# The deform strip's work reordered, and each convolution issued in two pieces

## The edit

The offset convolution of the next strip is issued in two parts (taps 0 to 4, and 5 to 8) after taps 0 and 1, instead of three after taps 1 to 3, and its turn after tap 3 instead of 4. Each ordinary convolution is issued as two halves after two successive taps (2 and 3, 6 and 7) instead of whole (after 5, and after 8). The last filter product of a strip stands behind the first transposes of the next strip, and the strip's output is evicted and stored by ScalarE in the next strip. ScalarE copies the taps two strips ahead at tap 7 instead of one strip ahead at tap 0, and evicts the second convolution's shared sum at tap 8 of its own strip instead of tap 1 of the next. VectorE writes the positions after tap 4 instead of 5, with the mixes and combines at other taps. The load of the taps' window stands ahead of the table's transfers in its queue.

```diff
@@ -1484,16 +1484,16 @@
                     sp.sem_inc(spare, 1)
                     src = rows_of(y1, 2 * c + s // 4, u, 1) if second else rows_of(d["x1"], 2 * c + s // 4, u, 0)
                     sp.dma_start(window(conv_x[:, e], u), src).then_inc(conv_ld[e], 16)
+                if tables or s + 2 < STRIPS:
+                    sp.wait_ge(win_free, STRIPS * n + s + 1)
+                    sp.sem_inc(spare, 1)
+                    load_taps(n + 1 if s + 2 >= STRIPS else n, (s + 2) % STRIPS)
                 if tables:
                     if s == 0:
                         for q in range(2):
                             load_table(n, q)
                     for q in TABLE_STRIPS[s]:
                         store_table(n, q)
-                if tables or s + 2 < STRIPS:
-                    sp.wait_ge(win_free, STRIPS * n + s + 1)
-                    sp.sem_inc(spare, 1)
-                    load_taps(n + 1 if s + 2 >= STRIPS else n, (s + 2) % STRIPS)
 
             def load_table(n, q):
                 sp.wait_ge(tab_s, STRIPS * n + q + 1)
@@ -1532,10 +1532,10 @@
                 if part == 0:
                     pe.wait_ge(taps_s, st + 1)
                     pe.wait_ge(off_s, st + 1)
-                for t in range(3 * part, 3 * part + 3):
+                for t in range(5 * part, min(5 * part + 5, K)):
                     ins = nc.tensor.matmul(ps_off[:], w_off[:, t], taps[:, j, t % 3, t // 3 * W:(t // 3 + ROWS) * W],
                                            start=(t == 0), stop=(t == 8))
-                if part == 2:
+                if part == 1:
                     ins.then_inc(off_ps, 1)
 
             def turn_offsets(st):
@@ -1546,16 +1546,19 @@
                     ins = nc.tensor.transpose(ps_f[:, q * 2 * K:(q + 1) * 2 * K], off[:, q * 128:(q + 1) * 128], ident[0:2 * K, 0:2 * K])
                 ins.then_inc(f_ps, 1)
 
-            def conv(ci, e, second):
-
-                pe.wait_ge(mixed_s, ci + 3)
-                pe.wait_ge(y_s, ci + 1)
+            def conv(ci, e, second, half):
+
+                if half == 0:
+                    pe.wait_ge(mixed_s, ci + 3)
+                    pe.wait_ge(y_s, ci + 1)
                 wide = w2 if second else w1
-                for m, w in enumerate((wide[:, 0:3], w_plus[:, int(second)], w_minus[:, int(second)], wide[:, 6:9])):
+                filters = (wide[:, 0:3], w_plus[:, int(second)], w_minus[:, int(second)], wide[:, 6:9])
+                for m in (2 * half, 2 * half + 1):
                     for x in range(3):
-                        ins = nc.tensor.matmul(ps_y[:, m], w[:, x], mixed[:, e, m, :, x:x + W],
+                        ins = nc.tensor.matmul(ps_y[:, m], filters[m][:, x], mixed[:, e, m, :, x:x + W],
                                                start=(x == 0), stop=(x == 2))
-                ins.then_inc(y_ps, 1)
+                if half == 1:
+                    ins.then_inc(y_ps, 1)
 
             def turn_table(n, q):
 
@@ -1568,7 +1571,7 @@
             def slot(n, c, s, second, tables):
                 st, j = STRIPS * n + s, s % 2
 
-                def weigh(k):
+                def weigh(st, j, k):
                     pe.wait_ge(t_read, K * st + k + 3)
                     if k == 0:
                         pe.wait_ge(dcn_s, st + 2)
@@ -1581,24 +1584,27 @@
                         ins = nc.tensor.transpose(ps_t[:, (K * j + k) % 2, t * 128:(t + 1) * 128], samp[:, (K * j + k) % 3, t], ident[:])
                     ins.then_inc(t_ps, 1)
                     if k:
-                        weigh(k - 1)
+                        weigh(st, j, k - 1)
+                    elif s:
+                        weigh(st - 1, 1 - j, K - 1)
                     if not last(s, tables):
-                        if 1 <= k <= 3:
-                            offsets(st + 1, 1 - j, k - 1)
-                        if k == 4:
+                        if k < 2:
+                            offsets(st + 1, 1 - j, k)
+                        if k == 3:
                             turn_offsets(st + 1)
                     if tables:
-                        if k == 3 and len(TABLE_STRIPS[s]) > 0:
+                        if k == 4 and len(TABLE_STRIPS[s]) > 0:
                             turn_table(n, TABLE_STRIPS[s][0])
                         if k == 7 and len(TABLE_STRIPS[s]) > 1:
                             turn_table(n, TABLE_STRIPS[s][1])
-                    if k == 5:
-                        conv(16 * n + 2 * s, 0, second)
-                    if k == 8:
-                        conv(16 * n + 2 * s + 1, 1, second)
-                weigh(K - 1)
-
-            for part in range(3):
+                    if k in (2, 3):
+                        conv(16 * n + 2 * s, 0, second, k - 2)
+                    if k in (6, 7):
+                        conv(16 * n + 2 * s + 1, 1, second, k - 6)
+                if s == STRIPS - 1:
+                    weigh(st, j, K - 1)
+
+            for part in range(2):
                 offsets(0, 0, part)
             turn_offsets(0)
             images(pe, slot)
@@ -1709,44 +1715,55 @@
                 st, i, j = STRIPS * n + s, STRIPS // 2 * n + s // 2, s % 2
                 strips = TABLE_STRIPS[s] if tables else ()
                 ci = 16 * n + 2 * s
+                def keep_dcn(st, i, j):
+                    act.wait_ge(o_ps, K * (st + 1) + 2)
+                    act.wait_ge(dcn_st[j], 16 * (i + 1))
+                    nc.scalar.activation(dcn[:, j], ps_o[:], ACT.Identity, bias=b_d[:]).then_inc(dcn_s, 1)
+
+                def store_dcn(st, j):
+                    act.wait_ge(dcn_s, st + 3)
+                    act.sem_inc(spare, 1)
+                    act.dma_start(d["dcn1"][ds(st, 1)].rearrange("a c n -> (a c) n"), dcn[:, j]).then_inc(dcn_st[j], 16)
+
                 for k in range(K):
-                    if k == 1 and s:
-                        evict(ci - 1, second)
-                    if k == 7:
-                        evict(ci, second)
-                    if k == 4 and len(strips) > 0:
-                        copy_table(n, strips[0])
-                    if k == 8 and len(strips) > 1:
-                        copy_table(n, strips[1])
                     act.wait_ge(t_ps, K * st + k + 3)
                     act.wait_ge(o_ps, K * st + k + 1)
                     nc.scalar.activation(samp_t[:, (K * j + k) % 2], ps_t[:, (K * j + k) % 2], ACT.Copy).then_inc(t_read, 1)
+                    if k == 0:
+                        norm(n, c, s, 0, second)
+                        if s:
+                            keep_dcn(st - 1, STRIPS // 2 * n + (s - 1) // 2, 1 - j)
+                    if k == 2 and not last(s, tables):
+                        copy_offsets(st + 1)
+                    if k == 4:
+                        evict(ci, second)
+                    if k == 8:
+                        evict(ci + 1, second)
                     if not (last(s, tables) and k >= K - 2):
                         first_corner(i, K * j + k + 2)
-                    if k == 0 and not last(s, tables):
-                        copy_taps(n + 1 if s == STRIPS - 1 else n, (s + 1) % STRIPS, STRIPS // 2 * n + (s + 1) // 2 + 1)
-                    if k == 1 and len(strips) > 0:
-                        normalize(n, strips[0])
-                    if k == 2:
-                        norm(n, c, s, 0, second)
+                    if k == 1:
+                        if s:
+                            store_dcn(st - 1, 1 - j)
+                        if len(strips) > 0:
+                            normalize(n, strips[0])
+                    if k == 2 and s:
+                        store(n, c, s - 1, 1, second)
                     if k == 3:
-                        if not last(s, tables):
-                            copy_offsets(st + 1)
-                        if s:
-                            store(n, c, s - 1, 1, second)
+                        norm(n, c, s, 1, second)
                     if k == 5:
+                        if len(strips) > 0:
+                            copy_table(n, strips[0])
                         if len(strips) > 1:
                             normalize(n, strips[1])
-                        norm(n, c, s, 1, second)
-                act.wait_ge(o_ps, K * (st + 1) + 2)
-                act.wait_ge(dcn_st[j], 16 * (i + 1))
-                nc.scalar.activation(dcn[:, j], ps_o[:], ACT.Identity, bias=b_d[:]).then_inc(dcn_s, 1)
-                act.wait_ge(dcn_s, st + 3)
-                act.sem_inc(spare, 1)
-                act.dma_start(d["dcn1"][ds(st, 1)].rearrange("a c n -> (a c) n"), dcn[:, j]).then_inc(dcn_st[j], 16)
-                store(n, c, s, 0, second)
+                    if k == 7:
+                        store(n, c, s, 0, second)
+                        if tables or s + 2 < STRIPS:
+                            copy_taps(n + 1 if s + 2 >= STRIPS else n, (s + 2) % STRIPS, STRIPS // 2 * n + s // 2 + 2)
+                    if k == 8 and len(strips) > 1:
```

(16 more changed lines are left out.)

## What the kernel has to compute

```python
# layer 0 (phases before the change) leaves x; layer 1, per image of 128 channels, 64 x 64:
def _L1_conv_ref(x, w_off, b_off, w_d, b_d, w1, b1, g1, beta1, w2, b2, g2, beta2):
    offset = conv3x3(x, w_off, b_off)             # 18 channels: y and x of 9 taps
    d_out = deform_conv3x3(x, offset, w_d, b_d)   # bilinear samples at shifted positions, 9 taps
    out = jax.nn.relu(batchnorm(conv3x3(x, w1, b1), g1, beta1))
    out = batchnorm(conv3x3(out, w2, b2), g2, beta2)
    return jax.nn.relu(d_out + out)
...
x = x + _L0_conv_ref(_gn(x), ...)
x = x + _L1_conv_ref(_gn(x), ...)                 # x: (8, 128, 64, 64) f32, _gn: group norm
```

## Baseline

| what | us |
|---|---|
| median of 3 runs (8394.1 to 8426.62) | 8421.39 |
| the profiled execution, its span | 8420.81, 8418.8 |
| busy in the span: TensorE, VectorE, ScalarE, GpSimd | 6719.8, 6666.5, 4964.6, 5276.8 |
| busy within 6400 to 7200 us (deform phase): TensorE, VectorE, ScalarE, GpSimd | 571.85, 606.33, 354.86, 555.74 |
| mean granted TensorE clock in that window, share of full speed | 0.85 |
| busy share of the DMA engines in that window, and what they moved | 0.75, 228 GB/s |

### One profiled run, no edit

How to read it: one execution, slowest core, us unless ns; L and a number is a source line. 1 busy time by engine, 2 the same in 40 slices (tenths; PEclk the granted TensorE clock), 3 DMA queues, 4 the chain that set the end, 5 groups by cost and what they waited for, 6 DMA issues and landing times. The chain is left out here.

```text
span 8418.8 us, 206162 instructions
## 1 busy us (share of the span) xinstructions
PE 6719.8 (80%) x64859; PEld 4515.0 (54%) x64859; DVE 6666.5 (79%) x14740; ACT 4964.6 (59%) x9659; POOL 5276.8 (63%) x6320
## 2 busy tenths in 40 slices
PE   6699979999999999999989677777777677777770
PEld 2488857777777676766767433333333333333330
DVE  7687879888989888888889577777777777777773
ACT  3222278888989888888888544444444444444441
POOL 1111167777777777677777477676767676767760
PEclk8899989899999999899999788888888888888885
DMA  5444388788878788788878577777777777777768
GB/s 218 154 121 121 119 186 195 177 189 189 193 185 198 185 188 184 176 191 188 189 182 196 141 231 232 223 232 223 232 223 226 231 232 223 232 224 230 214 200 323
DMA packets 736828, 1682.83 MB, mean 200 GB/s; under 512 B 83765, under 2 KB 156727, under 8 KB 724095
## 3 DMA queue, kind: packets, MB, share of 16 engines
q1 hardware_dynamic: 490383, 871.11, 41.8%
q0 software_dynamic: 208496, 731.38, 28.6%
q10 hardware_dynamic: 36864, 67.13, 2.2%
HBM read 1441.40 MB, written 227.90 MB: 198 GB/s over the span
## 5 line engine op out<-in xcount | busy, mean ns | idle before, releaser
L1777 POOL DMA_INDIRECT f_got<-columns,f_index x2304 | 2347.0, 1019 | 1095.6 <-issue 744.1
L1862 DVE SCALAR_TENSOR_TENSOR f_samp<-f_got,f_wts,f_samp 128x128 f32<-128x128 f32 x6912 | 1952.9, 347 | 100.6 <-ACT f_samp L1650 21.5
L948 POOL TENSOR_TENSOR s_prodp<-s_prodp 128x384 f32<-128x384 f32 (+1 forms) x2048 | 1493.5, 729 | 718.1 <-DVE s_prodp L1197 498.6
L1025 PEld LDWEIGHTS s_ps_s<-s_fx,s_tent 64*128 64x128 f32 x24576 | 1582.9, 201 | 564.7 <-issue 312.6
L1025 PE MATMUL s_ps_s<-s_fx,s_tent 64*128 64x96 f32 x24576 | 1756.4, 293 | 134.6 <-issue 59.3
L1084 ACT ACTIVATE s_dist<-s_px,s_jcol 128x512 f32<-128x512 f32 x2304 | 1633.3, 709 | 48.0 <-issue 32.1
L1089 ACT ACTIVATE s_tent<-s_dist 128x512 f32<-128x512 f32 x2304 | 1429.3, 621 | 160.8 <-PE s_ps_s L1025 104.2
L1197 DVE TENSOR_TENSOR s_prod<-s_ps_s,s_roww 128x768 f32<-128x768 f32 x1280 | 1200.5, 950 | 198.6 <-PE s_ps_s L1025 169.2
L1210 DVE TENSOR_REDUCE s_samp<-s_prod 128x128 f32<-128x768 f32 x1280 | 1206.3, 943 | 0.0
L1197 DVE TENSOR_TENSOR s_prodp<-s_ps_s,s_roww 128x768 f32<-128x768 f32 x1024 | 972.8, 950 | 224.6 <-PE s_ps_s L1025 124.4
L1723 ACT ACTIVATE f_sampt<-f_ps_t 128x512 f32<-128x512 f32 x576 | 343.2, 596 | 1306.9 <-PE f_ps_t L1581 1235.6
(11 more groups left out here) (206 smaller groups left out, 8230.0 us busy)
## 6 DMA issues: line engine op xcount, KB each, us to landing
s_px<-px_pos SPq DMA_DIRECT2D x1152, 512.0 KB, 6.6
f_got<-columns,f_index POOLq DMA_INDIRECT x2304, 3.9
columns<-o_zeros POOLq DMA_DIRECT2D x64, 544.5 KB, 5.0
y<-f_y ACTq DMA_DIRECT2D x128, 256.0 KB, 4.3
columns<-f_turned SPq DMA_DIRECT2D x224, 128.0 KB
o_win<-off SPq DMA_DIRECT2D x66, 330.0 KB, 5.2
s_fx<-fx SPq DMA_DIRECT2D x128, 160.0 KB, 7.5
ym_pos<-o_ym POOLq DMA_DIRECT2D x65, 288.0 KB, 2.4
```

The costliest lines, as they stand in the source:

```text
L948: nc.gpsimd.tensor_tensor(row(to, wide), row(to, wide), row(by, wide), ALU.add).then_inc(add_s, 1)
L1025: ins = nc.tensor.matmul(at(slice(0, C)), tent[own, l % TENTS, t * 128:(t + 1) * 128], fx[own, j, r0:r0 + count, g:g + CPG], start=True, s ...
L1777: pool.indirect_dma_start(got[:, g, t], None, table, bass.IndirectOffsetOnAxis(index[:, j, q:q + 1], 1)).then_inc(got_ld[g], 16)
L1862: ins = nc.vector.scalar_tensor_tensor(out, src, w, out, ALU.mult, ALU.add)
```

## Measured

Faster: a run takes 3.6% less time than it did.

The changed kernel took 8105.48 us (median of 4 runs, 8093.3 to 8110.78) against 8417.11 us: a ratio of 0.9636, 95% interval 0.9615 to 0.9657, so 3.6% faster. The profiled execution took 8110.78 us with a span of 8109.1 us.

What follows compares the result with a forecast made beforehand. GpSimd's gather issuing was to become the bound: 64 times 47.5 us is 3040 us, at most 316 us less, of which some 40 us stay. About 280 us off 8421 gives 8140 us, range 8085 to 8240.

Steps and rivals of the forecast that it cites:

- The bound and the sum: Deform phase: GpSimd's issuing, 47.5 us a strip, becomes the bound; 64 strips make 3040 us, about 280 us come off.
- Why the index was late: VectorE stalls in the combine for the sum ScalarE evicts behind the taps' copy: 9.61 us in one strip, 650.0 in all.
- The positions one tap earlier: VectorE writes the next strip's positions after tap 4 instead of tap 5; no size of its own given.
- TensorE's smaller pieces: TensorE gets smaller pieces of work between taps, counted with the removal of VectorE's stall; no size of its own.
- What should stay of the waits: Image starts, the turn between the halves and a few late taps keep some 40 us of at most 316 us.
- the other side: ScalarE's normalization load behind four table stores and the output's eviction starve every strip 6 us more: about 8500 us, chance 0.04.

## Looking back

### Why the prediction was right in its time and too narrow in its cause

**The bound and the sum: right.** The prediction held that GpSimd, which needs 47.5 us to issue the 36 gathers of a strip, would become the bound once its waits for the index (the positions to gather, which VectorE writes) went, and that 280 us would come off. The strip's gathers went from 52.4 to 48.1 us, 276.0 us over the phase, of which the waits for the index are 216.0 us (266.8 to 50.8). It gave 8140 us, 8085 to 8240; 8105.48 was measured. Most of the 35 us between lie outside the gathers: the phase's first gather came 20.1 us earlier, which is luck, as it moves by 31 us among the six kernels of the experiments, and the end after the last gather was 13.6 us shorter.

On how a gather's row is read, the Trainium skill, "Perfetto Trace Analysis", section "DMA Instruction — SWDGE (GPSIMD)", says that the profiled end is when the last processor has written its descriptors and not when the data has moved. This case's rows agree: a gather stands as 1012 ns on GpSimd and lands 4.2 us after its issue (median), so its busy time is a cost of issuing.

**Why the index was late: the step that failed.** The prediction said that VectorE stood still because ScalarE evicted the shared sum (the convolution's partial sum that VectorE combines) behind its copy of the taps, and that the change's new places for the eviction and the copy, with smaller pieces on TensorE, remove the stall. In the very strip that it read, ScalarE had stood 6.83 us for the strip's output, which TensorE does behind the second convolution, before it came to that copy:

```profile
6227.26 0.69 ACT L1743 ACTIVATE f_dcn<-f_ps_o,f_bd 128x512 f32<-128x512 f32 x1 [6.83 <-PE f_ps_o L1575]
```

With the eviction moved alone, to the end of its own strip, the kernel took 8335.82 us beside 8402.79, only 67 us less: VectorE's wait for the sum fell from 635.7 to 241.3 us, but ScalarE stood 6.3 us a strip waiting for the second convolution in place of 6.7 us for the output, and VectorE waited instead for the corners and norms behind it. The copy's part, with the taps copied two strips ahead and the offset convolutions that they feed done earlier, brought 116 us alone (8285.73 beside 8402.12). And in the changed kernel the eviction still stands right behind the copy of the taps (2.52 us) and of one tap, and VectorE's waits for the sum are 52.5 us in all.

That the time came right in spite of this is in part luck. The sum was taken from GpSimd's issuing, which bounds the strip whatever removes the stall; but the change removed it by moving the convolutions from after taps 5 and 8 to taps 2, 3, 6 and 7, and of these the prediction named only the smaller pieces.

**The main cause, as the runs show it:** in the kernel before, the second convolution stood after tap 8, and everything it holds up (the strip's output on ScalarE, the eviction, the combine on VectorE) stood in one chain across the strip's boundary. VectorE, at the chain's end, wrote the index late. With the two convolutions one tap earlier, their evictions at taps 5 and 8 (before at tap 7, and at tap 1 of the next strip), the norm, mix and combine of the first a tap earlier, and nothing else of the change, the kernel took 8194.63 us beside 8402.12, 2.54% of the change's 3.64%; VectorE's wait for the shared sum fell from 635.7 to 46.0 us. The eviction is part of this and brought 67 us alone, so the rest, about 140 us if the two simply add, came with the convolutions' own place and what feeds them. How much of that is each convolution's part was not run apart, and neither was the strip's output, which the change also moves.

**The positions one tap earlier: right in direction only within the whole change.** The prediction counted the writing of the index after tap 4 instead of 5 with the rest. Put alone into the kernel before, with the offsets that it needs, it cost 209 us (8611.67 us beside 8402.79): it had covered the first convolution for VectorE, and the combine then waited 126 times instead of 63, 163.4 us in the new waits. Put back after tap 5 in the changed kernel it took 8170.66 us, a loss of some 62 us by the ratios to the kernel before (0.9710 and 0.9636). Here the step that hands the index over sooner paid only once VectorE no longer stalled.

**TensorE's smaller pieces: named, not priced, and small.** With whole convolutions at taps 3 and 7 the changed kernel took 8129.90 us, 0.45% of the ratio; the intervals, 0.9655 to 0.9707 and 0.9615 to 0.9657, just overlap.

**What should stay of the waits: the size right, the place wrong.** The prediction kept 40 us for image starts, the turn between the halves and late taps. GpSimd's waits for the index and for taps came to 50.8 and 45.1 us; less the 0.30 us that each of the 163 gathers would have stood anyway, 47 us. But 41.0 of the 50.8 us are six waits of 6.2 to 7.4 us, none at an image's start: each stands before the third strip of an image. What the prediction named as the way to the other side, the norm's load behind the table's stores, did come about in some strips, as these waits of ScalarE in the changed kernel show, which the kernel before has not:

```profile
ACT f_act L1676 <- DMA f_convx<-x: 82.3, 8, 11.5
ACT f_act L1673 <- DMA f_convx<-y: 60.5, 7, 11.7
```

They are 15 in 64 strips, 9.5 us each: one after each of the two strips of an image that store two pieces of the table, in the seven images that write one, and a short one at the turn between the halves. Each of GpSimd's six long waits ends 18.9 to 19.9 us after one of them, with a wait of VectorE for the norm between, as in this strip:

```profile
5277.71 0.92 ACT L1676 ACTIVATE f_act<-f_convx,f_gn 128x640 f32<-128x640 f32 x1 [11.03 <-DMA f_convx<-x]
...
5278.66 1.47 DVE L1891 TENSOR_TENSOR f_mixed<-f_act 128x264 f32<-128x264 f32 x4 [8.04 <-ACT f_act L1676]
...
5296.66 0.95 POOL L1795 DMA_INDIRECT f_got<-columns,f_index  x1 [6.76 <-DVEq L1864]
```

They did not starve every strip, as the other side would have needed. That these loads cause the six waits is read from the order of the times; no run took the loads out of the stores' way.

### What to carry to other kernels

When an engine waits for a step, look at what that step itself waits for before moving it: here a wait pushed off one engine returned on the next in order, until the longest piece of the chain (a convolution at the boundary of a loop) was given a place where other work covers it. Do this over one turn of the loop, for the idle time of an engine that is not fully busy too: VectorE had work for 39.5 of the 52.4 us of a strip, and its waits still decided when the index came. And try a reordered step against what it covered: work that lies between an issue and its use is a cover, and moving it uncovers the use.

### What the runs showed of the hardware

TensorE's granted clock, a share of its full 2.4 GHz, changed with the order of the work. In the kernel before, at one strip's boundary (stretch and its length in us, then TensorE's matmuls, its weight loads, VectorE, ScalarE and GpSimd busy with instruction counts, the granted clock, the share of the DMA engines, GB/s):

```profile
6228.50:6233.50 5.00, 1.12 (x2) 0.30 (x3) 0.00 (x0) 4.17 (x8) 3.78 (x5) 0.90 0.88 276
6233.50:6238.80 5.30, 5.30 (x6) 0.76 (x6) 4.13 (x13) 2.82 (x7) 4.08 (x5) 0.50 0.83 265
6241.70:6244.50 2.80, 2.80 (x8) 0.61 (x8) 2.77 (x10) 1.83 (x5) 2.02 (x2) 1.00 0.65 200
```

After 5.00 us in which TensorE was busy for 1.12 us it was granted half of its clock, 1.2 GHz, and six offset matmuls took 5.30 us; the next six, at the full 2.4 GHz, took 2.75 us. The changed kernel at the same place:

```profile
6235.10:6239.60 4.50, 4.49 (x11) 0.90 (x10) 4.17 (x14) 2.86 (x7) 3.28 (x5) 1.00 0.69 208
```

Here ten matmuls took 4.47 us at the full clock. Over the gathers' stretch TensorE's busy time fell from 2406.50 to 2265.57 us with the same matmuls (8070 and 8094 of them recorded), at a granted clock of 0.86 instead of 0.84. How much of the gain came by way of this was not separated from the order itself. The clock does not order the times: with the convolutions moved alone it was 0.87 and the kernel slower than the changed one, and with the eviction moved alone 0.83 and the kernel faster than the one before.
